# One core, gated attention block: keys-by-values computed once per 128 columns, its high part copied by ACT, POOL's order changed, three spare products in the head

### What is the reference?

```python
xn  = layernorm(x)
qk  = silu(ln(xn) @ Wqk.T + bqk); v = silu(ln(xn) @ Wv.T + bv); gate = silu(ln(xn) @ Wg.T + bg)
quad_q, lin_q, quad_k, lin_k = rope(qk[..., None, :] * gamma + beta)    # 32 wide each
attn     = relu(quad_q @ quad_k.T / 64 + bias) ** 2                     # within groups of 64
quad_out = attn @ v                                                     # v is 256 wide
lin_kv   = einsum('bgnd,bgne->bde', lin_k, v) / 256                     # per sequence, 32 x 256
lin_out  = einsum('bgnd,bde->bgne', lin_q, lin_kv)
att = layernorm((gate * (quad_out + lin_out)) @ Wo.T + bo)
ffn = sigmoid(xr @ Wr.T) * (square(relu(xk @ Wk.T)) @ Wv2.T)            # xr, xk mix x with its shift
out = x + att + ffn
```

### Which lines change?

Keys-by-values fills the four groups of 32 partitions with the two halves of `lin_kv` of the two sequences, so each product has 128 columns where it had 256, and nothing is written twice. ACT writes the high part in four activations of 32 x 128, waits for them, and copies it from partitions 0 to 31 to 32 to 63 with one activation of 32 x 512. DVE writes the low part in four pieces. The linear part and the next rotary heads wait for all five. On POOL the power of `rstds(u + 2)` comes ahead of `rstd3s(u - 1)` and `residuals(u)`. In the head PE does one spare product ahead of the first transposes and two behind them.

```diff
+KV = NB * EC + 1
             for u in range(units):
+                if u + 2 < units:
+                    rstds(u + 2)
                 if u:
                     rstd3s(u - 1)
                     residuals(u)
                 if u + 2 < units:
-                    rstds(u + 2)
                     shifts(u + 2)
                     half_ratios(u + 2)
...
             def low_kv(u):
                 for b in range(NB):
-                    dve.wait_ge(kvh_ready, NB * u + b + 1)
-                    dve.scalar_tensor_tensor(out=kvs[2 * QK:3 * QK, b, :],
-                                             in0=p_kv[2 * b * QK:(2 * b + 1) * QK, 0:E],
-                                             scalar=1.0 / SEQ, in1=kvs[0:QK, b, :].bitcast(F32),
-                                             op0=ALU.mult, op1=ALU.subtract).then_inc(kv_ready, 1)
+                    for c in range(EC):
+                        at = slice((EC * b + c) * QK, (EC * b + c + 1) * QK)
+                        wide = slice(c * P, (c + 1) * P)
+                        dve.wait_ge(kvh_ready, EC * (NB * u + b) + c + 1)
+                        dve.scalar_tensor_tensor(out=kvs[2 * QK:3 * QK, b, wide], in0=p_kv[at, 0:P],
+                                                 scalar=1.0 / SEQ, in1=kvs[0:QK, b, wide].bitcast(F32),
+                                                 op0=ALU.mult, op1=ALU.subtract).then_inc(kv_ready, 1)
...
                 for b in range(NB):
-                    act.activation(kvs[0:2 * QK, b, :], p_kv[2 * b * QK:2 * (b + 1) * QK, 0:E],
-                                   ACT.Identity, scale=1.0 / SEQ).then_inc(kvh_ready, 1)
+                    for c in range(EC):
+                        at = slice((EC * b + c) * QK, (EC * b + c + 1) * QK)
+                        act.activation(kvs[0:QK, b, c * P:(c + 1) * P], p_kv[at, 0:P], ACT.Identity,
+                                       scale=1.0 / SEQ).then_inc(kvh_ready, 1)
+                act.wait_ge(kvh_ready, NB * EC * (u + 1))
+                act.activation(kvs[QK:2 * QK, :, :], kvs[0:QK, :, :].bitcast(F32), ACT.Identity
+                               ).then_inc(kv_ready, 1)
...
                 for t in range(2):
                     for b in range(NB):
-                        for r in (2 * b, 2 * b + 1):
-                            last = pe.matmul(p_kv[r * QK:(r + 1) * QK, 0:E], lk[:, 2 * b + t, :],
-                                             v[:, 2 * b + t, :], start=(t == 0), stop=(t == 1))
+                        for c in range(EC):
+                            last = pe.matmul(p_kv[(EC * b + c) * QK:(EC * b + c + 1) * QK, 0:P],
+                                             lk[:, 2 * b + t, :], v[:, 2 * b + t, c * P:(c + 1) * P],
+                                             start=(t == 0), stop=(t == 1))
                 last.then_inc(kv_done, 1)
...
-                pe.wait_ge(kv_ready, NB * (u + 1))
+                pe.wait_ge(kv_ready, KV * (u + 1))
...
             pe.wait_ge(ident_loaded, 16)
+            keep_warm(1, (6,))
             transposes(0)
+            keep_warm(2, (6,))
             pe.wait_ge(w_split, 2)
```

More of the change, by code:

```diff
@@ L869, in warm_up, with keep_warm @@
                 pe.wait_ge(idle_ready, 1)
-                for i in range(WARM):
-                    pe.matmul(ps[:, (0, 1, 6)[i % 3], :], idle[:],
+                keep_warm(WARM, (0, 1, 6))
+            def keep_warm(count, banks):
+                for i in range(count):
+                    pe.matmul(ps[:, banks[i % len(banks)], :], idle[:],
                               idle[:].unsqueeze(1).to_broadcast([P, NT, P]), start=True, stop=True)
@@ L927, in rotary_heads @@
                 if n:
-                    pe.wait_ge(kv_ready, NB * n)
+                    pe.wait_ge(kv_ready, KV * n)
                 else:
```

### Where does the old version spend its time?

The page is one execution under the profiler, slowest core; times in us unless marked ns, Lnnn a source line. Parts: engine busy times, 40 slices in busy tenths (PEclk is TensorE's granted clock), DMA queues, the critical chain, the costliest instruction groups (busy, mean ns, idle before and its releaser), DMA issues.

```text
span 127.1 us, 3007 instructions
## 1 busy us (share of the span) xinstructions
PE 119.8 (94%) x963; PEld 94.7 (75%) x963; DVE 90.7 (71%) x301; ACT 94.5 (74%) x194; POOL 83.4 (66%) x101
## 2 busy tenths in 40 slices
PE   6979999999999999999999999999999999999950
PEld 2445777788689978797679868997779767986940
DVE  0677997799757974887667875797485666478573
ACT  1638798996889788877889598978887783877240
POOL 5456349964995499476976499449948736665061
PEclk9999999999999999999999999999999999999996
DMA  4964320024021602033202502030204011100202
GB/s 113 286 128 160 95 103 8 0 71 139 5 85 30 166 11 88 14 95 101 60 27 53 154 8 83 21 103 0 83 10 104 19 41 41 46 0 0 85 0 85
DMA packets 12545, 8.64 MB, mean 68 GB/s; under 512 B 2193, under 2 KB 10898, under 8 KB 12530
## 3 DMA queue, kind: packets, MB, share of 16 engines
q1 hardware_dynamic: 10672, 6.80, 18.3%
q10 hardware_dynamic: 1858, 1.66, 5.2%
HBM read 5.36 MB, written 2.11 MB: 59 GB/s over the span
## 4 chain that ended last, share of the span: by engine, by line
PE 82%; ACT 10%; issue 4%; DVE 2%; ACTq 0%; POOL 0%; DVEq 0%; POOLq 0%
PE ps L1005 11%; PE ps L1035 9%; PE ps L997 6%; PE ps L977 6%; PE ps L987 6%; PE ps L934 5%; PE ps L871 4%; PE ps L902 4%; PE ps L909 4%; PE ps L1024 4%; PE ps L906 3%; PE ps L962 3%; PE ps L907 3%; PE ps L944 3%; PE ps L1014 3%
## 5 line engine op out<-in xcount | busy, mean ns | idle before, releaser
L344 POOL TENSOR_TENSOR lqs<-qb,lqs 32x512 fp32r<-32x512 f32 x8 | 10.3, 1293 | 13.4 <-ACT lqs L711 10.5
L1005 PEld LDWEIGHTS ps<-a,v 128*128 128x128 f32 x128 | 14.9, 191 | 3.3 <-issue 3.3
L1005 PE MATMUL ps<-a,v 128*128 128x128 f32 x128 | 16.4, 281 | 0.0
L1035 PE MATMUL ps<-wo,gated 128*128 128x128 f32 x128 | 15.7, 276 | 0.1
L1035 PEld LDWEIGHTS ps<-wo,gated 128*128 128x128 f32 x128 | 14.9, 192 | 0.3 <-issue 0.3
L374 POOL TENSOR_TENSOR rstd<-var,mhalf 128x4 f32<-128x4 f32 x7 | 7.1, 1018 | 10.6 <-DVE var L548 10.6
L527 DVE TENSOR_TENSOR gated<-ps,g 128x512 f32<-128x512 f32 x14 | 9.0, 686 | 7.1 <-PE ps L1014 7.1
L367 POOL TENSOR_TENSOR rest<-ffn,xb 128x512 f32<-128x512 f32 x8 | 10.2, 1280 | 5.4 <-DVE ffn L535 4.8
L906 PE MATMUL ps<-xhi,whi 128*128 128x512 f32 x24 | 12.9, 538 | 0.7 <-issue 0.7
L741 ACT ACTIVATE v<-ps 128x512 f32<-128x512 f32 x16 | 9.4, 594 | 5.1 <-PE ps L946 4.4
L296 POOL TENSOR_TENSOR rstd<-var,mhalf 128x8 f32<-128x8 f32 x7 | 11.6, 1655 | 1.8 <-DVE var L442 1.5
(11 more groups left out here) (108 smaller groups left out, 314.7 us busy)
## 6 DMA issues: line engine op xcount, KB each, us to landing
X<-in_x SPq DMA_DIRECT2D x7, 256.0 KB, 4.5
Q<-ratio_rows SPq DMA_DIRECT2D x7, 256.0 KB, 3.4
out_y<-Y SPq DMA_DIRECT2D x7, 256.0 KB, 2.2
lqs<-lqs ACTq DMA_DIRECT2D x8, 64.0 KB, 2.0
ratio_rows<-qT SPq DMA_DIRECT2D x28, 0.5 KB
kb<-kl ACTq DMA_DIRECT2D x7, 64.0 KB, 2.0
w<-in_weights SPq DMA_DIRECT2D x1, 320.0 KB, 9.8
w<-in_weights SPq DMA_DIRECT2D x1, 288.0 KB, 3.4
```

The costliest lines, as they stand in the source:

```text
L344: pool.tensor_tensor(lqs[QK:2 * QK, :], qb[0:QK, :], lqs[0:QK, :].bitcast(F32), ALU.subtract).then_inc(lq_ready, 1)
L1005: pe.matmul(p_att[:, c, tile(t)], v[:, t, c * P:(c + 1) * P], a2[:, t, :], start=(t == 0), stop=False, skip_group_check=True)
L1035: last = pe.matmul(bank[:, tile(t)], gated[:, c, tile(t)], wo[:, c, :], start=False, stop=(c == EC - 1), skip_group_check=True)
```

### How fast was the old version?

| what | before |
|---|---|
| median of 3 runs | 129.73 us (128.78 to 129.9) |
| the profiled execution: time, and span | 129.74 us, span 127.1 us |
| granted TensorE clock over the span | 0.992 |
| busy share of PE, ACT, DVE, POOL | 94%, 74%, 71%, 66% |
| the chain that ended last: PE, ACT, issue | 82%, 10%, 4% |
| from one unit's keys-by-values to the next one's, in the chain (61.47 to 75.29 us) | 13.82 us |

### What was predicted before the run?

TensorE sets the pace in steady units (13.82 us), their gain nearly given back through ACT; with unit 0 +0.7 us, last two units 0.6 us gained and spare products 0.2 us, about 0.3 us more: 130.0 us, range 127.0 to 131.8 us.

### Faster or slower?

Run time went up by 1.1%.

| | before | with the change |
|---|---|---|
| median | 129.75 us (6 runs, 128.78 to 131.08) | 130.73 us (6 runs, 129.69 to 130.91) |
| ratio to before | | 1.0114 (95% interval 1.0068 to 1.0159) |
| span of the profiled execution | 127.1 us | 128.3 us |
| granted TensorE clock | 0.992 | 1.00 |

The kernel became slower: by 1.0 us in the medians, 1.2 us in the spans and 1.1% in the ratio.

A forecast was written before the change was run, and what follows sets the result against it.

The forecast's parts named there:

- Keys-by-values will take about 0.55 us, 0.45 us less: Keys-by-values on TensorE: 1.00 us falls to about 0.55 us with half the columns, at most 3.6 us over eight units.
- ACT's work grows by 1.0 us, its idle time takes up 0.75 us, and 0.3 us is pushed on to the values' biases: ACT in a steady unit: four activations and a copy, about 1.75 us; idle time absorbs some 0.75 us, biases about 0.3 us later.
- The linear part is barely covered, or costs 0.2 us: Linear part: copy ends about 1.9 us after keys-by-values, against a quadratic part of 1.98 us; covered, or 0.2 us lost.
- So the gain of a steady unit is nearly given back, 0.1 us either way: Start of the next values: PE, 0.45 us earlier, waits for the values' bias; net 0.1 us either way per steady unit.
- Unit 0 loses 0.7 us, because its chain runs through ACT: Unit 0: the chain runs through ACT's activations, so its longer work is exposed; about 0.7 us more.
- The spare products may cost 0.2 us: Spare products on PE: may cost 0.2 us.
- The last two units keep 0.6 us: Last two units: less ACT work there, so they should keep about 0.6 us of gain.
- The other side: ACT's pieces cost less and each unit keeps 0.45 us, 126.3 us: Steady units: ACT's five pieces cost less than priced, values' biases come in time, 0.45 us kept per unit; faster given 0.30.

### Why the kernel became slower, and how far the prediction saw it

The main cause is the copy of the high part on ACT, 0.63 us in each unit. ACT has to write the values' biases before TensorE can accumulate the values on them, and behind the copy it comes too late for that. Left out in seven of the eight units, with all else of the change kept, the kernel took 127.28 us, and a steady unit (units 1 to 5) 13.41 us, where the full change has 13.98 us and the kernel before 13.82 us. With keys-by-values and its high and low part put back alone, the time was that of before (129.24 us against 129.32 us).

At the values the loss comes about so: before, the first bias ended at 69.42 us and TensorE began at 69.61 us; a start that waits follows the bias by 0.05 us, so the slack was 0.14 us. With the change the biases come 0.29 us later behind the unit's scores. That is 0.15 us more than the slack, and the unit grew by 0.16 us, while all that TensorE saved in keys-by-values became waiting.

The chain of waits (followed back from the last instruction) gives the same sum for a steady unit: keys-by-values -0.43 us (1.00 to 0.57); linear part +0.27 us (0.48 to 0.71, and 0.04 ahead of it); start of the values +0.31 us (0.12 to 0.39, and 0.04 ahead of it). That is +0.15 us; measured was 13.98 - 13.82 = 0.16 us. The products are as long as before in the timeline; the two terms are starts that came too late to begin ahead of the end of the products before them.

Point by point:

- *Keys-by-values will take about 0.55 us, 0.45 us less.* Right: 0.57 us. One thing bears on it that the prediction left unsaid: products with 32 columns of weights run beside each other. In the kernel after, the sixteen instructions of keys-by-values take 0.57 us, while the sixteen of the quadratic part, with as many columns streamed but 128 columns of weights, take 1.98 us. The Trainium skill, TensorEngine Tiling (Array Packing), section Key Properties, says that tiles of the array can load weights and multiply in parallel; these two numbers agree with it. Half the columns then still nearly halve the time.
- *ACT's work grows by 1.0 us, its idle time takes up 0.75 us, and 0.3 us is pushed on to the values' biases.* Right: ACT's busy time in a unit went from 11.46 to 12.41 us (+0.95), the waits of 0.33 us ahead of the high part and 0.48 us ahead of `kl` are gone, and the biases start 0.29 us later.
- *The linear part is barely covered, or costs 0.2 us.* The second, 0.27 us, though the copy ended 0.11 us ahead of the end of the quadratic part (65.13 against 65.24 us). The prediction set the copy's end against the quadratic part's 1.98 us; but the linear part had begun 0.24 us ahead of that end, and this start is what the copy had to meet. In the full change this wait changes nothing more, since ACT is later still at the values. With ACT's output bias left out it is what the unit has left to pay (13.66 against 13.41 us).
- *So the gain of a steady unit is nearly given back, 0.1 us either way.* This is the term that was mis-sized. The sum took it as nothing, and it was +0.17 us in each of units 1 to 5, 0.84 us together, the larger part of the measured loss. The mechanism and the biases' delay were right; but a bias that ended near 69.4 us, 0.3 us later, is at 69.7 us, behind the 69.61 us at which TensorE had begun, and the start follows it by 0.05 us. These rows gave about 0.15 us more for a unit, and not a balance.
- *Unit 0 loses 0.7 us, because its chain runs through ACT.* Right: +0.73 us. With keys-by-values put back alone, unit 0 took 14.62 us, as before (14.64 us); with the change, 15.37 us.
- *The spare products may cost 0.2 us.* The scores of unit 0 come 0.15 us later. In the chain 0.32 us of a spare product stand ahead of the first transposes, which then take 0.44 us in place of 0.59 us. With the whole change but keys-by-values the time was not distinguishable from before, so a total cost or gain of the spare products and POOL's order is below what the runs resolve. They may do something else: of the 19 runs of the kernel before that were taken beside the experiments, seven had a mean granted clock of about 0.98 over the span and took 129.41 to 130.73 us, while all ten runs with keys-by-values put back alone had 0.990 or more. No run took the spare products out alone, so what keeps the clock up is not shown.
- *The last two units keep 0.6 us.* Nearly, 0.52 us, but by luck in part: unit 6 of the kernel before held a DMA issue on ACT of 0.94 us in place of 0.51 us, in its chain, and took 14.12 us; with the old keys-by-values in the run that kept the rest, it took 13.82 us. Against that, the change is worth 0.14 us in unit 6 and, with 0.04 us, next to nothing in unit 7. So the reason given, less work on ACT, did not hold to this extent. In unit 6 the values no longer wait, but the linear part still has its 0.71 us in the chain, which gives back 0.27 of the 0.43 us. In unit 7 DVE was held by the end of the unit before (2.84 us for its `Y`), began the low part 0.66 us later than ACT the high part, where it is 0.29 us in a steady unit, and ended it 0.14 us ahead of the linear part's start.
- *The other side: ACT's pieces cost less and each unit keeps 0.45 us, 126.3 us.* It did not come about: the pieces and the copy cost what they were priced at, or a little more (the copy 0.63 us for 0.57 us).

The forecast of 130.0 us was 0.7 us short of 130.73 us: it had the direction of its middle right and saw 0.3 us of the loss, where the medians show 1.0 us. By the profiled executions it would have been farther off without the long unit 6 of the kernel before. The weight between no change and slower was set about even (0.40 within 1%, 0.30 slower), and the result lies at that border: 0.8% by the medians, 1.1% by the ratio.

### What carries over to other kernels?

A saving on the engine that sets the pace is worth only what the other engines' deadlines leave: before one moves work onto an engine that is 74% busy, find on its timeline the next product of it that the pacing engine waits for, and compare the slack there with the work added, less the idle time in between. Here 1.0 us was added, and 0.8 us of idle time took up most of it. The biases that TensorE waits for came 0.29 us later, the slack was 0.14 us, and the 0.15 us beyond it lengthened the unit, while the 0.43 us saved on TensorE became waiting. The busy share alone showed no such thing: ACT ended at 79%, and TensorE's share did not move.

Measure that slack to the start of the product that waits, not to the end of the products ahead of it. TensorE began both groups 0.24 us ahead of that end as long as nothing held them up, so a copy that ended 0.11 us ahead of it still came too late.

### What had not been expected of the hardware

Consecutive activations can overlap: the four of the normalization, 0.48 us each, take 1.65 us together in the kernel after, so they start about 0.39 us apart. The four activations of the high part, 0.27 us each, take 1.15 us, so they start 0.29 us apart, one behind the other without overlap. They differ from the others in reading another group of 32 partitions each; no run here separates this from other causes.

The copy of 32 x 512 from SBUF to SBUF took 0.63 us, where activations of 32 x 512 from PSUM took 0.59 us. The Trainium skill, ScalarE: Activation LUTs, section What ACT_TABLE_LOAD costs, gives 186 ns and 0.833 ns for each element of a partition for an activation with immediate scale and bias; by it the copy is estimated at 613 ns and a piece of 128 at 293 ns, against 631 and 268 ns measured. The trace agrees within 10%. The activation's time follows the row's length, also where only 32 partitions are in use: 0.27 us for 128 elements and 0.63 us for 512.
